# First 128 tokens of an attention and expert block: unsplit float32 scores in two row tiles

**Profile.** The page is one execution under the profiler, slowest core; times in us unless marked ns, Lnnn a source line. Parts: engine busy times, 40 slices in busy tenths (PEclk is TensorE's granted clock), DMA queues, the critical chain, the costliest instruction groups (busy, mean ns, idle before and its releaser), DMA issues.

```text
span 207.3 us, 4457 instructions; the slowest of 8 cores (203.3 to 207.3 us)
## 1 busy us (share of the span) xinstructions
PE 196.3 (95%) x1484; PEld 156.5 (75%) x1484; DVE 157.1 (76%) x390; ACT 163.8 (79%) x398; POOL 126.5 (61%) x177
## 2 busy tenths in 40 slices
PE   6697999999999999999999999999999999999993
PEld 6594667587678778578776778768898999886782
DVE  1269899999777669887788775645898766799872
ACT  2058789899799678899678986974997999998660
POOL 2312454899987867899768995487296000897300
PEclk9889999999999999999999999999999999999999
DMA  4950049034621304703020030000000029400001
GB/s 67 289 185 0 2 157 238 14 98 109 172 80 55 101 12 94 187 17 104 0 88 16 0 101 5 3 0 3 0 0 3 2 11 243 157 0 2 3 0 52
DMA packets 14023, 13.84 MB, mean 67 GB/s; under 512 B 1576, under 2 KB 10920, under 8 KB 14000
## 3 DMA queue, kind: packets, MB, share of 16 engines
q1 hardware_dynamic: 13424, 13.35, 24.3%
q10 hardware_dynamic: 576, 0.20, 0.5%
HBM read 10.12 MB, written 0.28 MB: 50 GB/s over the span
## 4 chain that ended last, share of the span: by engine, by line
PE 63%; DVE 16%; DMA 8%; ACT 4%; issue 4%; POOL 2%; SPq 2%; DVEq 0%; ACTq 0%
PE bank_o L405 13%; PE bank_s L309 13%; PE bank_t L323 12%; DVE t_KL L701 7%; PE bank_s L423 5%; PE bank_qkv L265 4%; PE bank_yu L360 4%; DMA t_PT<-gates 4%; DMA t_wk<-wkT_dram 3%; PE bank_qkv L292 3%; PE bank_t L450 2%; SPq L821 2%; DVE t_nmax L590 2%; PE bank_s L278 2%; POOL t_PT L997 1%
## 5 line engine op out<-in xcount | busy, mean ns | idle before, releaser
L755 POOL TENSOR_SCALAR t_prob<-t_prob,t_rden 128x512 f32<-128x512 f32 x64 | 45.3, 709 | 23.7 <-DVE t_rden L603 22.1
L590 DVE TENSOR_REDUCE t_nmax<-bank_s 128x1 f32<-128x512 f32 x64 | 43.8, 685 | 10.7 <-PE bank_s L309 9.6
L701 DVE TENSOR_TENSOR t_KL<-t_prob,t_KH 128x256 fp32r<-128x256 f32 (+1 forms) x68 | 39.9, 608 | 13.0 <-ACT t_KH L557 12.6
L490 ACT ACTIVATE t_prob<-bank_s,t_nmax 128x512 f32<-128x512 f32 x64 | 44.2, 690 | 6.2 <-DVE t_nmax L590 5.4
L505 ACT ACTIVATE t_PT<-bank_t 128x512 f32<-128x512 f32 x64 | 38.2, 599 | 9.3 <-PE bank_t L323 9.0
L548 ACT ACTIVATE t_prob<-bank_s,t_b 128x256 f32<-128x256 f32 (+1 forms) x68 | 34.7, 510 | 8.4 <-PE bank_s L423 7.4
L323 PEld LDWEIGHTS bank_t<-t_ident,t_prob 128*128 128x128 f32 x256 | 30.9, 140 | 10.6 <-POOL t_prob L755 2.1
L323 PE MATMUL bank_t<-t_ident,t_prob 128*128 128x128 f32 x256 | 38.7, 274 | 0.0
L309 PE MATMUL bank_s<-t_KH,t_Q 128*128 128x512 f32 x64 | 31.1, 486 | 1.2 <-DVE t_Q L565 0.9
L405 PE MATMUL bank_o<-t_PT,t_V 128*64 128x256 f32 x256 | 31.2, 385 | 0.0
L557 ACT ACTIVATE t_KH<-t_prob 128x256 fp32r<-128x256 f32 (+1 forms) x68 | 30.3, 446 | 0.0
(11 more groups left out here) (217 smaller groups left out, 422.9 us busy)
## 6 DMA issues: line engine op xcount, KB each, us to landing
t_raw<-w1r_dram SPq DMA_DIRECT2D x8, 256.0 KB, 2.8
t_raw<-w2r_dram SPq DMA_DIRECT2D x8, 256.0 KB, 3.4
t_PT<-gates SPq DMA_DIRECT2D x8, 256.0 KB, 6.7
t_KH<-t_KH SPq DMA_DIRECT2D x6, 256.0 KB, 3.6
t_KL<-t_KL SPq DMA_DIRECT2D x6, 256.0 KB, 4.0
t_wk<-wkT_dram SPq DMA_DIRECT2D x2, 256.0 KB, 6.9
t_wq<-wqT_dram SPq DMA_DIRECT2D x1, 512.0 KB, 8.6
t_wv<-wvT_dram SPq DMA_DIRECT2D x1, 512.0 KB, 10.0
```

Of the source, the lines that this page charges most:

```text
L490: act.activation(prob[:, r, :], bank_s[k % RING_S][:], ACT.Exp, bias=nmax[:, r:r + 1], accum_out=den[:, r:r + 1]).then_inc(exp_done, 1)
L590: dve.tensor_reduce(nmax[:, r:r + 1], bank_s[k % RING_S][:], AX.X, ALU.max, negate=True).then_inc(max_done, 1)
L701: dve.tensor_tensor(GL[:, v % RING_G, 0:n], g_buffer(v), GH[:, v % RING_G, 0:n], ALU.subtract).then_inc(g_lo, 1)
L755: pool.tensor_scalar(prob[:, r, :], prob[:, r, :], rden[:, r:r + 1], 1.0, ALU.mult, ALU.mult).then_inc(p_scaled, 1)
```

**Old kernel.**

| what | value |
| --- | --- |
| median of 3 runs | 210.49 us (209.43 to 230.23) |
| span of the profiled execution | 207.3 us (cores 203.3 to 207.3) |
| TensorE busy (PE) | 196.3 us, 95% |
| ScalarE, VectorE, GpSimd busy | 163.8, 157.1, 126.5 us |
| granted TensorE clock, 0 to 10 us and 10 to 20 us | 0.92, 0.91 |
| granted TensorE clock, 20 to 150 us | 1.00 |
| DMA, read from HBM | 10.12 MB |

**Computes.**

```python
h = _layernorm(x) * (1 + ca) + sa                     # x: (8, 512, 128)
xq, xk, xv = h @ wq.T, h @ wk.T, h @ wv.T             # each (8, 512, 1024)
q, k, v = (t.reshape(8, 16, 512, 64) for t in (xq, xk, xv))   # no transpose: 16 groups of 32 tokens,
scores = softmax(q @ k.T * 64 ** -0.5)                # each 32 tokens x 16 chunks of 64 = 512 positions
x = x + ga * ((scores @ v).reshape(8, 512, 1024) @ wo.T)
h = _layernorm(x) * (1 + cb) + sb
x = x + gb * ffn(h)                                   # 2 shared experts, 8 routed ones, 2 of them taken
```

**Change tried.** The first quarter's keys and queries are kept as plain float32 in `PT`, with even groups in partitions 0 to 63 and odd groups in 64 to 127. ScalarE and VectorE each copy half of every PSUM bank, the factor 64 ** -0.5 applied in the copy of the queries. The scores of an even and an odd group are issued as a pair, each with 64 rows of the array (`tile_position`). The order of the first quarter's tiles changes accordingly (`PLACES`). Tokens 128 to 511 come in one DMA behind the first half of `wq`, and their statistics are taken together.

```diff
+PLACES = [(2 * (k // 8) + k % 2, k % 8 // 2) for k in range(KQ)] + [divmod(k, IT) for k in range(KQ, TILES)]
...
+        KF, QF = PT[:, 2:4, 0, :], PT[:, 2:4, 1, :]
...
-        first_k, first_q = (bank_s[0], bank_s[1], bank_s[2], bank_qkv), (bank_yu, bank_o)
+        first_qk = (bank_s[2], bank_qkv, bank_yu, bank_o)
...
+        def first_parts(f, odd, m):
+
+            buf = (KF, QF)[f // 2][HALF[m], :, :].rearrange("p g (c o t) -> p o c g t", o=2, t=GT)
+            return (buf[:, odd, 4 * (f % 2):4 * (f % 2) + 4],
+                    first_qk[f][HALF[odd], :].rearrange("p (c g m t) -> p m c g t", c=4, m=2, t=GT)[:, m])
...
+        def pe_first(pe, f):
 
             w, half = (wk, wq)[f // 2], f % 2
...
+            pe.wait_ge((wk_loaded, wq_loaded)[f // 2][half], 16)
+            pe.wait_ge(h_ready, 1)
             for c in range(4):
                 pair = 4 * half + c
...
+                mm = pe.matmul(first_qk[f][:, c * P:(c + 1) * P], w[:, pair * P:(pair + 1) * P], hT[:, 0, :],
+                               start=True, stop=True)
+            mm.then_inc(first_done, 1)
...
-        def pe_first_k(pe, n):
...
+        def pe_first_score(pe, k):
+
+            need = {0: 6, 4: 8}.get(k, 0)
+            wait(pe, first_act, need)
+            wait(pe, first_dve, need)
+            for n in (k, k + 1):
+                g, i = PLACES[n]
+                rows = HALF[g % 2]
+                wait(pe, exp_done, n - RING_S + 1)
+                pe.matmul(bank_s[n % RING_S][:], QF[rows, g // 2, i * P:(i + 1) * P], KF[rows, g // 2, :],
+                          start=True, stop=True, tile_position=(g % 2 * DH, 0)).then_inc(s_done, 1)
+
         def pe_score(pe, k):
-            if k < TILES:
+            if k < KQ:
+                if k % 2 == 0:
+                    pe_first_score(pe, k)
+            elif k < TILES:
...
-                pe.wait_ge(t_out, 8 * p + IT + 2 * (half + 1))
+                pe.wait_ge(t_out, 8 * p + (IT * (half + 1) if p < 2 else IT + 2 * (half + 1)))
...
+        def act_first(act, f):
+            act.wait_ge(first_done, f + 1)
+            for m in range(2):
+                out, sums = first_parts(f, 0, m)
+                act.activation(out, sums, ACT.Copy, scale=(1.0, float(DH) ** -0.5)[f // 2]).then_inc(first_act, 1)
...
+        def dve_first(dve, f):
+            dve.wait_ge(first_done, f + 1)
+            for m in range(2):
+                out, sums = first_parts(f, 1, m)
+                dve.tensor_scalar(out, sums, (1.0, float(DH) ** -0.5)[f // 2], None, ALU.mult).then_inc(first_dve, 1)
...
-            sp.dma_start(wq[:], dram["wqT"]).then_inc(wq_loaded, 16)
+            for i in range(2):
+                cols = slice(i * 4 * P, (i + 1) * 4 * P)
+                sp.dma_start(wq[:, cols], dram["wqT"][:, cols]).then_inc(wq_loaded[i], 16)
+                if i == 0:
+                    sp.dma_start(x[:, 1:, :], xr[:, 1:, :]).then_inc(x_loaded[1], 16)
...
-            for n in range(4):
-                pe_first_k(pe, n)
-            for f in range(2, 4):
-                pe_qk(pe, 0, f)
+            for f in range(4):
+                pe_first(pe, f)
...
-            xr = dram["x"].rearrange("(q p) c -> p q c", p=P)
-            for q in range(1, QUADS):
-                act.dma_start(x[:, q, :], xr[:, q, :]).then_inc(x_loaded[q], 16)
...
-            statistics(1)
             dve.wait_ge(silu_ready, 1)
             dve.tensor_copy(scB[:], sc[:].to_broadcast([P, P])).then_inc(silu_ready, 1)
-            statistics(2)
-            dve_first_k(dve, 0)
-            dve_first_k(dve, 1)
-            statistics(3)
-            dve_first_k(dve, 2)
-            dve_first_k(dve, 3)
+            for f in range(2):
+                dve_first(dve, f)
+            dve.wait_ge(x_loaded[1], 16)
+            statistics(range(1, QUADS))
+            dve_first(dve, 2)
             for q in range(1, QUADS):
                 normalized(q)
-            for f in range(2, 4):
-                for odd in range(2):
-                    dve_qk(dve, 0, f, odd)
+            dve_first(dve, 3)
```

More of the change, by code:

```diff
@@ L122, in program @@
         wmod = raw[:].rearrange("p r k n -> p (r k n)")[:, 0:6 * C]
-        stats, mv, rstd = sb("stats", [P, 6]), sb("mv", [P, QUADS, 2]), sb("rstd", [P, QUADS])
+        stats, mv, rstd = sb("stats", [P, QUADS, 6]), sb("mv", [P, QUADS, 2]), sb("rstd", [P, QUADS])
         sign, signT = sb("sign", [P, 2, C]), sb("signT", [P, 1])
@@ L173, in program @@
         wmod_loaded = [sem("wmod_loaded%d" % i) for i in range(2)]
-        x_loaded = [sem("x_loaded%d" % q) for q in range(QUADS)]
-        wk_loaded = [sem("wk_loaded%d" % i) for i in range(2)]
-        wq_loaded, hq_ready, wv_loaded, wo_loaded = sem("wq_loaded"), sem("hq_ready"), sem("wv_loaded"), sem("wo_loaded")
+        x_loaded = [sem("x_loaded%d" % q) for q in range(2)]
+        wk_loaded, wq_loaded = ([sem("%s_loaded%d" % (w, i)) for i in range(2)] for w in ("wk", "wq"))
+        hq_ready, wv_loaded, wo_loaded = sem("hq_ready"), sem("wv_loaded"), sem("wo_loaded")
         expert_loaded = [sem("expert_loaded%d" % i) for i in range(RING_W)]
@@ L181, in program @@
             "mv_ready", "rstd_ready", "z_ready", "zT_done", "h_ready"))
-        first_k_done, qk_done, part_hi, part_lo, k_copied, v_done, v_ready = map(sem, (
-            "first_k_done", "qk_done", "part_hi", "part_lo", "k_copied", "v_done", "v_ready"))
+        first_done, first_act, first_dve, qk_done, part_hi, part_lo, k_copied, v_done, v_ready = map(sem, (
+            "first_done", "first_act", "first_dve", "qk_done", "part_hi", "part_lo", "k_copied", "v_done", "v_ready"))
         s_done, max_done, exp_done, rden_done, p_scaled, t_done, t_out, pv_done, o_dve, o_act, y_done = map(sem, (
@@ L215, in o_half @@
                     bank_o[HALF[m], :].rearrange("p (c o t) -> p o c t", o=2, t=GT)[:, odd])
-        def qk_bank(quad, f):
-            return first_q[f - 2] if quad == 0 else bank_qkv
         def v_bank(quad, slot):
@@ L249, in program @@
         LATE_UNITS = range(len(A_AT), NU + END)
+        def pe_first(pe, f):
+            w, half = (wk, wq)[f // 2], f % 2
+            pe.wait_ge((wk_loaded, wq_loaded)[f // 2][half], 16)
+            pe.wait_ge(h_ready, 1)
+            for c in range(4):
+                pair = 4 * half + c
+                mm = pe.matmul(first_qk[f][:, c * P:(c + 1) * P], w[:, pair * P:(pair + 1) * P], hT[:, 0, :],
+                               start=True, stop=True)
+            mm.then_inc(first_done, 1)
         def pe_qk(pe, quad, f):
             w, half = (wk, wq)[f // 2], f % 2
[L255 to L262, removed]
+            if quad == 1 and f == 0:
+                pe.wait_ge(first_act, 4)
+                pe.wait_ge(first_dve, 4)
+            if quad > 1 or f > 1:
+                pe.wait_ge(v_ready, GQ * quad + f - f % 2)
+            if f % 2:
+                pe.wait_ge(part_lo, 2 * (4 * (quad - 1) + f))
+            pe.wait_ge(*((h_ready, quad + 1) if f < 2 else (hq_ready, quad)))
             for c in range(4):
                 pair = 4 * half + c
-                mm = pe.matmul(qk_bank(quad, f)[:, c * P:(c + 1) * P], w[:, pair * P:(pair + 1) * P], (hT, hTq)[f // 2][:, quad, :],
+                mm = pe.matmul(bank_qkv[:, c * P:(c + 1) * P], w[:, pair * P:(pair + 1) * P], (hT, hTq)[f // 2][:, quad, :],
                                start=True, stop=True)
             mm.then_inc(qk_done, 1)
-        def pe_first_k(pe, n):
[L271 to L280, removed]
         def pe_v(pe, quad, slot):
@@ L286, in pe_v @@
             if quad == 0 and slot == 2:
-                pe.wait_ge(part_lo, 8)
+                pe.wait_ge(first_act, 8)
+                pe.wait_ge(first_dve, 8)
             if quad and slot % 2 == 0:
-                pe.wait_ge(part_lo, 2 * (4 * quad + slot) + 4)
+                pe.wait_ge(part_lo, 2 * (4 * (quad - 1) + slot) + 4)
             rows = wv[:].rearrange("p (a c d) -> p c a d", c=4, d=DH)
@@ L294, in pe_v @@
             mm.then_inc(v_done, 1)
+        def pe_first_score(pe, k):
[8 more added lines that the diff above has]
+                          start=True, stop=True, tile_position=(g % 2 * DH, 0)).then_inc(s_done, 1)
         def pe_score(pe, k):
-            if k < TILES:
+            if k < KQ:
+                if k % 2 == 0:
+                    pe_first_score(pe, k)
+            elif k < TILES:
                 quad, kq = divmod(k, KQ)
                 par, slot, i = quad % 2, kq // IT, k % IT
[L300 to L305, removed]
+                if kq == 0:
+                    pe.wait_ge(part_lo, 8 * quad)
                     pe.wait_ge(k_copied, 64 * quad)
@@ L480, in act_qk @@
             for odd in range(2):
-                act.wait_ge(qk_done, 4 * quad + f - 1)
+                act.wait_ge(qk_done, 4 * (quad - 1) + f + 1)
                 act.activation(into_groups((KH, Q)[f // 2], HALF[0], quad % 2, f % 2, odd),
```

(38 more changed lines are left out.)

**Forecast.** The prediction took the first 20 us as bounded by key weights, matmuls and VectorE, then TensorE 95% busy. A 1.5 us earlier first maximum, perhaps 0.3 to 0.6 from loads, made about 2 us off 210: 208.2 us, range 205.5 to 211.5.

**After the run.** The edit cost 1.4% of the run time.

The changed kernel takes 213.01 us, median of 4 runs (212.72 to 213.83). The ratio to the kernel before is 1.0143, 95% interval [1.0108, 1.0178]: 3.0 us slower. The forecast was 208.2 us. Some executions of either kernel have one die at a lower clock and take longer (the 230.23 us of the kernel before is one), and unless said otherwise the ratios and medians leave them out.

The account below looks back on a forecast made before the run.

Parts of the forecast that it names:

- If two row tiles run side by side, a pair costs 0.9 us and nothing is lost: First-quarter scores on TensorE: an unsplit pair side by side takes 0.9 us, against 0.94 us for a split pair.
- the rule behind it, four times a 128-column matmul: First-quarter scores: one unsplit 512-column matmul should take four times a 128-column one, 0.9 us.
- The first maximum starts 1.5 us earlier: Kernel start: with less TensorE and VectorE work, the first row maximum starts near 17.3 instead of 18.77 us.
- the 0.3 to 0.6 us I gave them: Kernel start: moving 192 KB of tokens behind the key weights may bring these 0.3 to 0.6 us earlier.
- The risk that I had named without a price: Before the transposes: TensorE pauses and may run slowly for a while afterwards; no size given.
- A gain at the start is kept to the end, and nothing later gets shorter: After the first 20 us: TensorE is 95% busy, so an earlier start should last; later work does not shorten.
- The rival I named: Score pairs: row tiles do not overlap, 1.8 us each, adding 7 us; 215.5 us. Slower by over 2%: 0.08.

**Why the prediction was wrong.**

The forecast was 208.2 us, 2 us faster than the kernel before; measured were 213.0 us, 3.0 us slower.

**Main cause.** The change issues the scores of two tiles in one slot, with three PSUM banks for scores (the banks take TensorE's output until ScalarE's exponential has read it). The second tile of a pair, k + 1, writes the bank of tile k - 2, whose exponential in many slots is still to come. TensorE takes its matmuls in order, so the second matmul starts late, the first runs alone on half of the array, and all that is queued behind waits. With a fourth bank for the first 16 tiles, and one small matmul moved to another bank to make room, the time fell from 213.0 to 210.2 us (ratio to the kernel before 1.002 [0.997, 1.007] instead of 1.014), and the stretch from the row maximum of tile 0 to that of tile 20 from 36.9 to 33.7 us (31.9 us in the kernel before). With the pair order alone put into the kernel before, split keys and all, the time rose to 212.5 us (ratio 1.011 [1.005, 1.017]). The Trainium skill, page "TensorEngine Tiling (Array Packing)", section "Gotcha 1: PSUM Pressure", says that row tiling raises the pressure on PSUM, since different row tiles write to different banks and the software has to synchronise them. The runs agree that banks were short: the fourth takes back 3.1 of the 5.0 us that the stretch lost at full clock. They also show that the pairing needs it even without row tiles, as the same bank takes 1.7 us off the split kernel in pairs.

**If two row tiles run side by side, a pair costs 0.9 us and nothing is lost: the step that failed.** Its half on the array held: an undisturbed pair takes 1.13 us, a single matmul 1.12 us, so the second row tile is free. The page "TensorE: Matmul & The Clock Gate" of the Trainium skill, "The mechanism" in Part 3, has tiles start about 4 ns apart and matmuls start and end in program order; the trace agrees (18.56 and 18.56 us for the two tiles with four banks, and the value matmuls that start at 21.06 us behind the held pair). What failed is that I priced the pair as if it were always issued whole. Only four of eight took 1.13 to 1.22 us on a core at full clock; the others took 1.73, 2.11, 2.29 and, with the gap inside, 2.85 us. And 0.9 was too low even so: the rule behind it, four times a 128-column matmul, gives 1.06 us from the 1.06 us of a query group of four such matmuls. The measured 1.13 against the 0.94 us of four split matmuls makes 0.19 x 8 = 1.5 us, and the runs fit it with 1.3 us (33.7 us with unsplit scores against 32.4 us with split ones, both in pairs with four banks). The remaining 0.5 us stand in the split kernel with pairs and four banks as well (32.4 against 31.9 us). Whether the order or the moved matmul costs them is open.

**The first maximum starts 1.5 us earlier: about right on average, though the two profiled executions hide it.** There it started at 18.12 instead of 18.77 us on the slowest cores, and the medians of the cores were 17.0 and 16.9 us. But one kernel's cores start up to 3 us apart (15.6 to 18.8 us before), and two further profiled kernels with the old start had medians of 18.0 and 17.7 us. The spans of all executions say more. Their mean over cores was 206.3 us before (14 executions) and 209.6 us after (4 executions, another chip). From the first maximum to the end the profiled cores need a mean of 188.4 us before and 193.2 us after. By the difference the first maximum came at 17.9 us before and at 16.4 us after, an estimate; the changed kernel with its tokens loaded early, on the same chip as the 14, gives 16.3 us in the same way. The 18.77 us that I started from was the latest of eight cores. The steps on the way were mixed. The first key matmuls came 0.6 us earlier by the cores' median (7.5 and 6.9 us), the upper end of the 0.3 to 0.6 us I gave them. What I had not counted is that TensorE waited for the query weights (0.97 and 1.99 us on the slowest core). The risk that I had named without a price came true: after those pauses the clock was at a mean of 0.57 to 0.62 from 14 to 22 us on four cores and 0.79 on two, the first pair took 2.08 instead of 1.13 us, and the first quarter up to 0.9 us more. With idle transposes in the pauses the clock stayed at 1.00 and the extra time in the first quarter was gone. Loading the tokens early instead changed nothing (212.9 us).

**A gain at the start is kept to the end, and nothing later gets shorter: nearly held.** From tile 20 to tile 63 the cores need 78.2 to 78.3 us before and 78.0 to 78.2 us after; from there to the end they need a mean of 0.5 us less than before, which I had not expected and cannot explain. The 3.3 us by which the mean spans differ are made of -1.5 us at the start (the estimate above, so what the other terms leave), 5.5 us to tile 20 (5.0 at full clock, 0.5 by the low clock in the mean of the cores), and -0.2 and -0.5 us behind it.

**The rival I named** (row tiles that never overlap, 215.5 us) had the right symptom, pairs of about 2 us, but the wrong reason: it is a wait, and a bank takes it away.

**What to carry to other kernels.**

When two matmuls are to run side by side, both need their output bank free at the same time: count for the second of the pair how many tiles back its bank's last reader is, and give the ring one bank more than the unpaired order had (here four for three). A wait on one of them doesn't only undo the overlap; it holds the whole queue of an engine that was 94% busy here. To find it, look at the spread of one group's durations, not at its mean: here 1.13 to 2.29 us for the same pair on a core at full clock, with almost no idle time shown. And compare start times over many executions: one execution of each kernel put a gain of about 1.5 us at zero.

**What the runs showed of the hardware.**

- Two row tiles of 64 rows each, float32, 512 columns: 1.13 us for the pair, 1.12 us for one alone. Per tile that is 0.57 us, against 0.47 us for two split matmuls over all 128 rows.
- A row tile whose partner is late costs busy time, not idle time: the pair of 2.29 us is two matmuls of 1.12 us end to end, each on half of the array. On the slowest core TensorE's idle time before these matmuls is 0.6 us in all; on core 5 the wait for the bank is seen at the weight loads (3.3 us in four waits).
- The granted clock fell on six of eight cores after pauses of up to 2 us ahead of slot 0, although TensorE was then busy almost without a break. The means from 14 to 22 us, 0.57 to 0.62 on four cores and 0.79 on two, mean that some 6 to 7 us and 3.4 us of these 8 us ran at the lower level, 1.2 GHz. On the two other cores, with pauses of 0.7 and 1.5 us, it did not fall; with idle transposes in the pauses it stayed at 1.00 on every core.
